# Last phase of a two-layer transformer: batch 15's attention output turned first, input groups handled behind ready batches, last two batches scaled singly

## What was changed

TensorE turns batch 15's attention output before group 1's inputs. In steps 3, 4 and 5 each engine runs its step first and then the group work (`AFTER`); the rounding of group 2 stands in step 3 behind `round_gu` and ahead of silu, that of group 3 and its copy behind silu of step 6, and the clamp of group 3 behind the maximum of step 6. The wait for group 2's copy moves ahead of the down product of batch 0. Batches 14 and 15 get their scales one at a time on VectorE, which also computes their output scale and rounds batch 15; GpSimd's loop ends at batch 13. The unrolled steps at the end are nine where they were five.

```diff
@@ -1843,18 +1843,24 @@
         gt_done, gt_ready, d_done, out_ready = sem("gt_done"), sem("gt_ready"), sem("d_done"), sem("out_ready")
         stored, out_scaled = sem("stored_f"), sem("out_scaled")
         BESIDE = 3
+        AFTER = (3, 4, 5)
+        LATER = 6
+        LAST = B - 2
 
 
         def rest(eng, step, head):
 
 
             for h in range(BESIDE, 2 * G):
-                head(h)
+                if h not in AFTER:
+                    head(h)
                 step(h, h % 4)
-            with eng.Fori(2, B // 4) as i:
+                if h in AFTER:
+                    head(h)
+            with eng.Fori(2, B // 4 - 1) as i:
                 for j in range(4):
                     step(i * 4 + j, j)
-            for h in range(B, B + 5):
+            for h in range(B - 4, B + 5):
                 step(h, h % 4)
 
         def on_gpsimd(pool):
@@ -1862,7 +1868,7 @@
                 yield
             inputs.root(pool, NG - 1)
             w_down = c["w_scale"][:, 2:3].to_broadcast([P, 2])
-            for pair in range(B // 2):
+            for pair in range(LAST // 2):
                 b, r = 2 * pair + 1, 2 * (pair % 2) + 1
 
                 pool.wait_ge(scale_step, 2 * b + 2)
@@ -1891,8 +1897,6 @@
                 if h == 5:
                     inputs.scales(dve, NG - 1)
                     dve.wait_ge(inputs.scale_step, NG * inputs.STEPS)
-                if h == 6:
-                    clamp_x(NG - 1)
 
             def product(b, r):
                 wait(dve, gate_ready, b + 1)
@@ -1917,6 +1921,30 @@
                    .then_inc(scale_step, 1)
                 wait(dve, scale_step, b * 2 + 1)
                 dve.reciprocal(g_inv[:, pair], g_scl[:, pair]).then_inc(scale_step, 1)
+
+            def scale_last(b, r):
+
+
+                col, base = slice(r, r + 1), LAST * 2 + (b - LAST) * 3
+                wait(dve, out_scaled, LAST - 2)
+                wait(dve, scale_step, base + 1)
+                dve.tensor_scalar(g_scl[:, col], g_max[:, col], 1e-5, 1.0 / 127.0, ALU.max, ALU.mult)\
+                   .then_inc(scale_step, 1)
+                wait(dve, scale_step, base + 2)
+                dve.reciprocal(g_inv[:, col], g_scl[:, col]).then_inc(scale_step, 1)
+
+            def scale_out_last(b, r):
+                wait(dve, out_ready, b - 3)
+                dve.tensor_tensor(g_out[:, r:r + 1], g_scl[:, r:r + 1], c["w_scale"][:, 2:3], ALU.mult)\
+                   .then_inc(out_scaled, 1)
+
+            def round_last(b, r):
+
+                wait(dve, gt_done, b - 1)
+                wait(dve, scale_step, LAST * 2 + 6)
+                dve.tensor_scalar(gr[:, 1, :], gu[:, r, :], g_inv[:, r:r + 1], MAGIC, ALU.mult, ALU.add).then_inc(odd_ready, 1)
+                dve.wait_ge(odd_ready, b)
+                dve.tensor_scalar(gr[:, 1, :], gr[:, 1, :], MAGIC + 127.0, MAGIC - 128.0, ALU.min, ALU.max).then_inc(odd_ready, 1)
 
             def clamp_gu(b, s):
                 wait(dve, gt_ready, b + 1)
@@ -1935,9 +1963,17 @@
                     clamp_gu(h - 4, r % 2)
                 if exists(h - 1):
                     maximum(h - 1, (r - 1) % 4)
+                if isinstance(h, int) and h == LATER:
+                    clamp_x(NG - 1)
+                if isinstance(h, int) and LAST <= h - 1 < B:
+                    scale_last(h - 1, (r - 1) % 4)
+                    if h == B:
+                        round_last(h - 1, (r - 1) % 4)
                 if exists(h - 5):
                     tail(h - 5, (r - 5) % 4)
-                if exists(h - 1) and r % 2 == 0:
+                if isinstance(h, int) and LAST <= h - 1 < B:
+                    scale_out_last(h - 1, (r - 1) % 4)
+                if exists(h - 1) and r % 2 == 0 and not (isinstance(h, int) and h == B):
                     scales(h - 1, (r - 1) % 4)
 
             clamp_x(0)
@@ -1961,12 +1997,9 @@
 
             def head(h):
                 if h == 3:
-                    inputs.round(act, NG - 2)
+                    copy_x(1)
                 if h == 4:
                     copy_x(2)
-                if h == 6:
-                    inputs.round(act, NG - 1)
-                    copy_x(NG - 1)
 
             def silu(b, s):
                 wait(act, gu_done, b + 1)
@@ -1976,7 +2009,7 @@
                    .then_inc(gate_ready, 1)
 
             def round_gu(b, r):
-                wait(act, scale_step, b * 2 + 4)
+                wait(act, scale_step, LAST * 2 + 3 if isinstance(b, int) and b == LAST else b * 2 + 4)
 
                 wait(act, gt_done, b - 1)
                 act.activation(gr[:, r % 2, :], gu[:, r, :], ACT.Identity, bias=magic[:, 0:1], scale=g_inv[:, r:r + 1])\
@@ -1991,10 +2024,17 @@
             def step(h, r):
                 if exists(h - 4):
                     copy_gu(h - 4, r % 2)
-                if exists(h - 3) and (r - 3) % 2 == 0:
+                if isinstance(h, int) and h == B:
+                    round_gu(LAST, LAST % 4)
+                elif exists(h - 3) and (r - 3) % 2 == 0 and not (isinstance(h, int) and h == B + 1):
                     round_gu(h - 3, (r - 3) % 4)
+                if isinstance(h, int) and h == BESIDE:
+                    inputs.round(act, NG - 2)
                 if exists(h):
                     silu(h, r % 2)
+                if isinstance(h, int) and h == LATER:
+                    inputs.round(act, NG - 1)
+                    copy_x(NG - 1)
 
             yield
             copy_x(0)
@@ -2006,7 +2046,6 @@
             inputs.round(act, 1, (2, 3))
             yield
             step(2, 2)
-            copy_x(1)
             yield
             rest(act, step, head)
             yield
@@ -2020,9 +2059,12 @@
                 last.then_inc(xt_done, 1)
 
             def head(h):
+                if h == 3:
+                    turn_x(1)
+                    pe.wait_ge(c["x_ready"][1], B)
+                    pe.wait_ge(xt_ready, 2)
                 if h == 4:
                     turn_x(2)
-                    pe.wait_ge(xt_ready, 2)
                 if h == 2 * G - 1:
                     pe.wait_ge(xt_ready, NG)
 
@@ -2050,6 +2092,9 @@
                 else:
                     wait(pe, gt_ready, b + 1)
                     wait(pe, out_ready, b - 1)
+                if isinstance(b, int) and b == 0:
+
+                    pe.wait_ge(xt_ready, 3)
                 for k in range(FK):
                     last = pe.matmul(ps_d[:, s, 0:D], gq_t[:, s, k * P:(k + 1) * P], c["ffn_wq"][:, 2, k * D:(k + 1) * D],
                                      start=(k == 0), stop=(k == FK - 1))
@@ -2078,11 +2123,9 @@
             step(1, 1)
             yield
             step(2, 2)
+            yield
             pe.wait_ge(c["exp_done"][1], NQ * B)
-            turn_x(1)
-            yield
             pe.wait_ge(c["ot_ready"][1], B)
-            pe.wait_ge(c["x_ready"][1], B)
             yield
             rest(pe, step, head)
             yield
```

## The program it belongs to

```python
def _act_quant(x):
    scale = 127.0 / jnp.clip(jnp.max(jnp.abs(x), axis=-1, keepdims=True), 1e-05)
    xq = jnp.clip(jnp.round(x * scale), -128.0, 127.0) / scale
    return x + jax.lax.stop_gradient(xq - x)

def _bitlinear(x, w):
    return jnp.einsum('bsi,oi->bso', _act_quant(x), _weight_quant(w))

def _L1_ffn_ref(x, w_gate, w_up, w_down):        # 128 -> 512 -> 128
    gate = jax.nn.silu(_bitlinear(x, w_gate))
    up = _bitlinear(x, w_up)
    return _bitlinear(gate * up, w_down)
...
x = x + _L1_xattn_ref(_layernorm(x, axis=-1), ctx_1024, ctx_1024, mask_BxS2_if1, ...)
x = x + _L1_ffn_ref(_layernorm(x, axis=-1), L1_ffn_w_gate, L1_ffn_w_up, L1_ffn_w_down)
```

## Baseline

| | before |
|---|---|
| median of 3 runs | 382.36 us |
| profiled execution: its own time | 383.99 us |
| profiled execution: span | 382.2 us |
| mean granted TensorE clock | 0.929 |
| TensorE busy | 322.1 us (84%) |
| VectorE busy | 264.4 us (69%) |
| ScalarE busy | 214.4 us (56%) |
| GpSimd busy | 130.4 us (34%) |

### Its profile

How to read it: one execution, slowest core, us unless ns; L and a number is a source line. 1 busy time by engine, 2 the same in 40 slices (tenths; PEclk the granted TensorE clock), 3 DMA queues, 4 the chain that set the end, 5 groups by cost and what they waited for, 6 DMA issues and landing times.

```text
span 382.2 us, 9309 instructions
## 1 busy us (share of the span) xinstructions
PE 322.1 (84%) x3262; PEld 241.4 (63%) x3262; DVE 264.4 (69%) x725; ACT 214.4 (56%) x438; POOL 130.4 (34%) x213
## 2 busy tenths in 40 slices
PE   2466699999989999999999999949988887747854
PEld 0343677888767767767676767748777676434632
DVE  6566768899846853863534534796799899567894
ACT  2226156877876655344334344525876677846884
POOL 7325633234562112011010110136767475321342
PEclk9969569999999999999999999997999999955799
DMA  6747895555257733720360200122455440000111
GB/s 183 184 107 190 194 229 161 165 152 139 60 158 148 124 105 69 159 50 2 79 196 20 41 3 0 35 63 88 137 157 136 133 130 4 3 0 8 29 35 41
DMA packets 60332, 37.40 MB, mean 98 GB/s; under 512 B 46804, under 2 KB 54788, under 8 KB 60292
## 3 DMA queue, kind: packets, MB, share of 16 engines
q1 hardware_dynamic: 51780, 34.17, 34.8%
q10 hardware_dynamic: 8512, 2.71, 3.1%
HBM read 24.61 MB, written 9.44 MB: 89 GB/s over the span
## 4 chain that ended last, share of the span: by engine, by line
PE 55%; DVE 22%; DMA 6%; ACT 6%; SPq 4%; issue 4%; ACTq 1%; DVEq 0%
PE ps_ym L1650 15%; PE ps_h L1640 14%; DVE negs L1178 7%; PE ps_vn L1052 5%; PE ps_s L1016 4%; PE ps_e L1034 4%; DMA x_all<-in_x 3%; PE ps_oy L1087 2%; DVE gu L1904 1%; PE ps_oy L1077 1%; DVE negs L1186 1%; SPq L195 1%; DMA q_rows<-neg_t 1%; PE ps_tf L2043 1%; DVE g_max L1909 1%
## 5 line engine op out<-in xcount | busy, mean ns | idle before, releaser
L1178 DVE TENSOR_REDUCE negs<-ps_s 128x8 f32<-128x1024 f32 x64 | 77.6, 1219 | 12.3 <-PE ps_s L1016 11.6
L1263 ACT ACTIVATE probs<-ps_e 128x512 f32<-128x512 f32 x128 | 69.6, 594 | 13.1 <-PE ps_e L1034 11.6
L1559 DVE SCALAR_TENSOR_TENSOR x_all<-ps_ym,c_g,x_all 128x128 f32<-128x128 f32 (+1 forms) x128 | 35.9, 344 | 51.7 <-PE ps_ym L1650 48.2
L1650 PEld LDWEIGHTS ps_ym<-w,hid 128*128 128x128 f32 x512 | 61.0, 192 | 10.4 <-issue 8.7
L1764 ACT ACTIVATE hid<-ps_h,b 128x512 f32<-128x512 f32 x64 | 43.2, 687 | 37.5 <-PE ps_h L1640 36.3
L1650 PE MATMUL ps_ym<-w,hid 128*128 128x128 f32 x512 | 62.1, 275 | 0.0
L1640 PE MATMUL ps_h<-tok_t,w 128*128 128x512 f32 (+1 forms) x128 | 60.6, 596 | 0.0
L1034 PE MATMUL ps_e<-q_rows,k_rows 76*128 76x128 bf16 x512 | 44.7, 227 | 1.9 <-DMA q_rows<-neg_t 1.1
L1016 PE MATMUL ps_s<-k_rows,q_rows 72*128 72x128 bf16 (+1 forms) x512 | 42.9, 232 | 3.5 <-DVE rest L763 1.9
L1034 PEld LDWEIGHTS ps_e<-q_rows,k_rows 76*128 76x128 bf16 x512 | 35.6, 102 | 6.8 <-issue 1.9
L1016 PEld LDWEIGHTS ps_s<-k_rows,q_rows 72*128 72x128 bf16 (+1 forms) x512 | 34.3, 104 | 7.0 <-issue 5.2
(11 more groups left out here) (223 smaller groups left out, 538.2 us busy)
## 6 DMA issues: line engine op xcount, KB each, us to landing
k_rows<-k_dram SPq DMA_DIRECT2D x32, 288.0 KB
q_rows<-q_dram SPq DMA_DIRECT2D x32, 288.0 KB
k_dram<-parts SPq DMA_DIRECT2D x35, 128.0 KB, 2.7
q_dram<-parts SPq DMA_DIRECT2D x18, 128.0 KB, 2.2
w<-in_w SPq DMA_DIRECT2D x16, 128.0 KB, 2.6
ctx_t<-in_ctx_t SPq DMA_DIRECT2D x4, 256.0 KB, 7.1
out<-x_all SPq DMA_DIRECT2D x16, 64.0 KB, 1.5
x_all<-in_x ACTq DMA_DIRECT2D x1, 768.0 KB, 12.5
```

Source lines behind the costliest of these rows:

```text
L1178: dve.tensor_reduce(negs[:, b % 2, pair * PAIR:(pair + 1) * PAIR], ps_s[pair][:].rearrange("p n (h k) -> p (n h) k", h=HQ), AX_X, ALU.max, ...
L1263: act.activation(probs[:, s, q, :], ps_e[:, q % 2, :], ACT.Exp, scale=SCALE).then_inc(exp_done, 1)
L1559: dve.scalar_tensor_tensor(out=batch_of(x_all, g * G + j), in0=ps_y[:, e % 2, j * D:(j + 1) * D], scalar=c_g[:, j, e:e + 1], in1=batch_of( ...
L1650: last = pe.matmul(ps_y[:, e % 2, j * D:(j + 1) * D], hid[:, (e % 2) * M + m, j * P:(j + 1) * P], w2[:, e, m, :], start=(m == 0), stop=(m ...
```

## On the chip

The kernel needs nearly the same time, 0.43% more.

The changed kernel takes 383.41 us (median of 19 runs, 381.45 to 385.19) against 381.88 us before (19 runs, 379.02 to 383.90). The ratio is 1.0043, with a 95% interval of 1.0024 to 1.0063: slower by 0.9 to 2.4 us, where 5.1 us less were forecast.

The account below looks back on a forecast made before the run. It took the last phase as bound by nearly full VectorE from 365 us, and before that by pipeline fill with VectorE idle 6.0 of 20 us; 382.4 - 4.5 (fill) - 0.6 (end) = 377.3 us, range 374.0 to 380.4.

Parts of the forecast that it names:

- the 2.05 us wait ahead of batch 15's residual goes: Start of the fill: output's turn no longer stands behind group 1's, so VectorE's 2.05 us wait at 338.98 goes; within the 4.5.
- ready batches fill the holes: Fill, 335 to 355 us: batches 2 to 4 ahead of group 3's work; 4.5 of 6.0 idle us recovered, 2.05 included.
- the end is worth 0.6 us: Kernel's end: batch 14 rounded without waiting for 15, 15 by VectorE instead of GpSimd; chain from gr gains 0.6 us.
- The strongest case against, the clock: Gaps around 334 us stay, full clock returns later, TensorE at 1.2 GHz paces more batches; near 383 us; slower given 0.04.

## Looking back

### Why the prediction was wrong

The forecast was 377.3 us, 4.5 us from the fill of the last phase (335 to 355 us, before all groups of inputs are ready) and 0.6 us from its end. The kernel took 383.41 us against 381.88 before, ratio 1.0043 (1.0024 to 1.0063). Times within the last phase are counted from the start of ScalarE's table load for silu, and each comes from one profiled execution.

**The main cause.** The head start from turning batch 15's attention output first was lost at one place in TensorE's queue. The change put the turn of group 2's inputs behind the turn of batch 1's rounded products, which wait for GpSimd. Group 2's inputs were clamped at 339.86 us and turned at 343.34 us, behind products that GpSimd finished at 342.37 us; before, 1.20 us lay between clamp and turn. GpSimd was late because its queue takes the root of group 3's variance ahead of rounding batch 1, so two queues together made the wait. With that one turn moved ahead and all else of the change kept, the kernel took 0.9967 of the time before (0.9931 to 1.0002), against 1.0043 with the change; group 3's copy came 21.96 us after silu's table load instead of 23.82, and the phase ended after 48.82 us instead of 50.73. GpSimd's order alone was not changed in any run. The Trainium skill says in its page "PSUM — Partial Sum Buffer", section "Engine vs sequencer instructions", that the queues of ScalarE, VectorE and GpSimd are strictly first in, first out and that matmuls start and complete in program order. The trace agrees: a turn whose input had been ready for 3.48 us stood behind one whose input was not.

**Step: the 2.05 us wait ahead of batch 15's residual goes.** Right. The residual started 7.72 us after the table load instead of 9.85. And the gain was there to be had: the kernel before with this move alone had its copy of group 3 at 21.36 us instead of 23.32, and ran at 0.9964 of its time (0.9933 to 0.9995), about 1.4 us less.

**Step: ready batches fill the holes, and 4.5 of the 6.0 idle microseconds of VectorE are recovered.** This step failed. VectorE was busy 14.11 us from 335 to 355 us, against 14.01 before: the work was done earlier, and the idle time came later. As the traces read, the end of the fill is set by the chain of the input groups, from rounding through clamp, turn and copy to the next group, and not by how much VectorE has to do. From group 2's copy to group 3's it took 7.88 us before, 7.92 with the change, and 7.7 to 8.3 in every other order tried. Moving ready batches ahead of group 3's statistics, normalisation and scales put them in front of that chain: with TensorE's turn put right the reordered fill had group 3's copy at 21.96 us, and the old order with the output turned first had it at 21.36. The prediction counted idle time as if it could be bought back by order, and followed the chain only as far as its first wait. Even with TensorE's turn put right, the ratio was 0.9967, about 1.3 us, not 4.5.

**Step: the end is worth 0.6 us.** The part on batch 14 held: it was rounded 44.67 us after the table load instead of 46.28. But the end of the kernel hangs on batch 15, and by the traces the sign was wrong. Scaling batch 14 alone put its scale, reciprocal and output scale between two products on VectorE, which is busy 4.7 of 5 us there: the product of batch 15 starts 2.31 us after that of 14 instead of 1.65. VectorE's rounding of batch 15 (0.49 and 0.43 us instead of GpSimd's 0.69 and 0.61) gives back 0.22 us. The cost in the traces is 0.44 us at the same clock; with the end of the change alone on the kernel before, the ratio was 1.0018 (0.9981 to 1.0055), and with it undone in the changed kernel also 1.0018 (0.9988 to 1.0048), so the times alone do not settle its size.

**The strongest case against, the clock.** The prediction held that gaps around 334 us could stay, the clock come back later than before, and the time end near 383 us. The measured 383.41 us is close to that, but not by that way. The granted clock did fall earlier, in the window of 333 to 334 us instead of that of 334 to 335, and it returned earlier too, in 357 to 358 instead of 358 to 359, also when counted from the table load (about 29.0 us behind it instead of 29.7). Nor did it set the chain in the order of the change, where TensorE waits for GpSimd: in the changed kernel with its old end put back, whose granted clock was back at full for about 3 us ahead of group 2's turn, the copies of groups 2 and 3 came at 15.91 and 23.82 us, against 15.90 and 23.82 with the change. For the whole execution the clock is not ruled out as a part of the measured loss against the kernel before. The mean granted clock was 0.927 in 19 runs of the change, and 0.936 and 0.932 in 34 and 21 runs of the kernel before on two chips. Among these runs of the kernel before, 0.01 less clock went with 1.9 us more time, so by an estimate a difference of 0.005 to 0.009 goes with 1.0 to 1.7 us. But it does not explain what one move in TensorE's queue gave back: that kernel had 0.928 in 12 runs, nearly as little as the change, and took 0.9967 of the time before.

**What stays open.** The two profiled executions differ by 0.54 us in the phase (50.73 and 50.19 us), the measured times by 0.9 to 2.4 us. The 0.54 are made up of 0.50 more up to group 3's copy, 0.60 less from there to the product of batch 14, 0.66 more to the product of 15, and 0.02 less to the end, where the last down product ran at half clock (0.61 us). The 0.60 cannot be credited to batches done ahead: this stretch took 18.6 to 19.1 us in the three executions with the old order of the fill, and 18.5 to 18.9 in the five with the new one. The rest of the measured difference isn't seen in one pair of traces. The lower mean clock may hold it; why the changed kernel is granted less, while the two profiled phases spend about 24 and 25 us at half clock, no run shows.

### What to carry to other kernels

When a head start is given to one producer, follow it through every engine's queue to the end of the chain it feeds, and put what continues the chain ahead of an instruction that still waits for another engine. Idle time of the busiest engine is recoverable only as far as the chain that causes it becomes shorter; filling it with ready work moves it. On an engine that is nearly full, splitting a pair of small operations into singles is a cost per operation, even at the tail.

### What the runs showed of the hardware

TensorE's granted clock behaved differently in executions with the same program part. The new order of the fill had 0.50 from 340 to 345 us in one execution and 0.84 in another. In the kernel before with only the output turned first, the clock fell to half (1.2 GHz) at about 370.3 us, near the end. In the 2 us ahead of that TensorE was busy 1.46 us and VectorE 1.97, much as in the same stretch of the kernel before, 1.37 and 1.85, where the clock stayed full (window of that run):

```profile
370.00:375.00 5.00, 3.25 (x20) 2.62 (x20) 2.20 (x9) 2.40 (x4) 1.47 (x3) 0.53 0.14 39
```

From the product of batch 15 to the end that execution took 7.23 us, against 6.08 at full clock with the same instructions: 1.15 us, nearly as much as the whole measured gain of the move (about 1.4 us). A difference of half a per cent in this kernel can't be read from one trace unless the clock of the same stretch is compared first. The Trainium skill, in "TensorE: Matmul & The Clock Gate", section "What's actually happening", calls the number of slow matmuls at the start of one kernel variable from run to run. In these traces the clock differed in the middle and at the end too, between kernels that share the part in question.
